# The projection of edge features, computed in the query steps of attention instead of the first pass

## The diff under test

The first pass no longer loads, projects and stores the edge features. Attention loads the transposed edge features itself, in a ring of eight buffers, and TensorE projects each unit in its query step, into the second bank of the PSUM tile that holds the projected query; VectorE multiplies from there. The ring of reset masks grows from four to eight, and its refill waits for the scan and no longer for the product. Of the source rows' statistics, the first part is 15 units and no longer 25, computed by VectorE in every second query step and no longer behind the steps; the other units are spread two to a main step as before. In the first pass GpSimd gathers 14 tiles of destination rows and no longer 18.

```diff
@@ -101,7 +101,6 @@
     h_tab = [nc.dram_tensor(f"h{i}_table", (N_NODES + E_PAD, C), F32).ap() for i in (1, 2)] + [out]
     q_row = nc.dram_tensor("q_row", (1, E_PAD), F32).ap()
     goes_on_row = nc.dram_tensor("goes_on", (1, E_PAD), F32).ap()
-    e_rows = nc.dram_tensor("e_rows", (EDGE_UNITS * P, J * C), F32).ap()
 
     def dense_rows(table, first=0):
 
@@ -201,7 +200,7 @@
                     wait(pool, dst_got[u % DST_RING], 16 * J * (u // DST_RING))
                 gather(dst_h, x, dst_safe, dst_got[u % DST_RING], (t,))
 
-        EARLY_GATHERS, EARLY_DST = 9, 18
+        EARLY_GATHERS, EARLY_DST = 9, 14
 
         with phase() as st:
             w_t_sb = sb("w_t_sb", [C, ROUNDS, C], stack=st)
@@ -381,9 +380,8 @@
 
 
 
-        ASK_RING, E_RING, X_RING = 8, 4, 16
+        ASK_RING, X_RING = 8, 16
         STATS_EVERY, STATS_LAG = 4, 12
-        E_SLOTS = [len(range(k, EDGE_UNITS, E_RING)) for k in range(E_RING)]
         ASK_EVERY = 4
 
         with phase() as st:
@@ -402,12 +400,6 @@
             q_loaded = [sem(f"q_loaded{k}", st) for k in range(ASK_RING)]
             side_ones, sided, parted, ordered, counted, decoded, counts_out, counts_turned = (
                 sem(n, st) for n in ("side_ones", "sided", "parted", "ordered", "counted", "decoded", "counts_out", "counts_turned"))
-            e_t = [sb(f"e_t{k}", [C + 1, U], stack=st) for k in range(E_RING)]
-            e_out = [sb(f"e_out{k}", [P, J * C], stack=st) for k in range(E_RING)]
-            e_ps = [st.enter_context(nc.psum_tensor(f"e_ps{k}", [P, 512], F32)) for k in range(2)]
-            e_loaded = [sem(f"e_loaded{k}", st) for k in range(E_RING)]
-            e_stored = [sem(f"e_stored{k}", st) for k in range(E_RING)]
-            e_projected, e_copied = sem("e_projected", st), sem("e_copied", st)
             block = st.enter_context(nc.Block())
 
             @block.sync
@@ -451,17 +443,9 @@
                     nc.tensor.matmul(count[0:EDGE_UNITS, 0:U], unit_column[:, EDGE_UNITS - 1 - v:2 * EDGE_UNITS - 1 - v], order[v % 2][:],
                                      start=v == 0, stop=v == EDGE_UNITS - 1).then_inc(counted, 1)
 
-                def project(v):
-                    pe.wait_ge(e_loaded[v % E_RING], 16 * (v // E_RING + 1))
-                    wait(pe, e_copied, v)
-                    for j in range(J):
-                        last = nc.tensor.matmul(e_ps[v % 2][:, C * j:C * (j + 1)], e_t[v % E_RING][:, P * j:P * (j + 1)], w_e_sb[:], start=True, stop=True)
-                    last.then_inc(e_projected, 1)
-
                 pe.wait_ge(side_ones, 1)
                 for v in range(EDGE_UNITS):
                     compare(v)
-                    project(v)
                     if v:
                         add_up(v - 1)
                 add_up(EDGE_UNITS - 1)
@@ -476,9 +460,6 @@
                 for slot in range(ASK_RING):
                     last = nc.vector.memset(side[slot][:], 1.0)
                 last.then_inc(side_ones, 1)
-                for k in range(E_RING):
-                    last = nc.vector.memset(e_t[k][C:C + 1, :], 1.0)
-                last.then_inc(e_copied, 1)
                 for u in range(DENSE_UNITS):
                     slot = u % X_RING
                     dve.wait_ge(x_loaded[slot // 2], 16 * (u // X_RING + 1))
@@ -543,21 +524,6 @@
 
             @block.scalar
             def _(act):
-                def load_edges(v):
-                    if v < EDGE_UNITS:
-                        act.dma_start(e_t[v % E_RING][0:C, :], edge_t[:, v * U:(v + 1) * U]).then_inc(e_loaded[v % E_RING], 16)
-
-                def edges_out(v):
-                    act.wait_ge(e_projected, v + 1)
-                    wait(act, e_stored[v % E_RING], 16 * (v // E_RING))
-                    nc.scalar.copy(e_out[v % E_RING][:], e_ps[v % 2][:, 0:J * C]).then_inc(e_copied, 1)
-                    load_edges(v + E_RING)
-                    act.wait_ge(e_copied, v + 2)
-                    act.dma_start(e_rows[v * P:(v + 1) * P, :], e_out[v % E_RING][:]).then_inc(e_stored[v % E_RING], 16)
-
-                act.wait_ge(e_copied, 1)
-                for v in range(E_RING):
-                    load_edges(v)
                 def take_sides(v):
                     if v < EDGE_UNITS:
                         act.wait_ge(q_loaded[v % ASK_RING], 32 * (v // ASK_RING + 1))
@@ -565,13 +531,10 @@
 
                 for v in range(3):
                     take_sides(v)
-                for v in range(EDGE_UNITS):
-                    edges_out(v)
-                    take_sides(v + 3)
+                for v in range(3, EDGE_UNITS):
+                    take_sides(v)
                 act.wait_ge(x_step, MOMENT_STEPS)
                 nc.scalar.activation(x_moment[:, DELTA], x_moment[:, VAR], ACTF.Sqrt).then_inc(x_rooted, 1)
-                for k in range(E_RING):
-                    act.wait_ge(e_stored[k], 16 * E_SLOTS[k])
 
             @block.gpsimd
             def _(pool):
@@ -819,7 +782,7 @@
                         wait(pool, added[slot], q.adds_before[slot])
 
                 for p in range(all1.padded() // 2):
-                    gather_destinations(pool, min(EARLY_DST + 13 * p // 8, E_TILES), min(EARLY_DST + 13 * (p + 1) // 8, E_TILES))
+                    gather_destinations(pool, min(EARLY_DST + 14 * p // 8, E_TILES), min(EARLY_DST + 14 * (p + 1) // 8, E_TILES))
                     add_pair(all1, 2 * p)
                 all_stored(all2)
                 gather(src_h, h1, src_row, got_h[0])
@@ -1169,14 +1132,14 @@
             def ring(what, shape):
                 return [sb(f"att_{what}{k}", shape, stack=st) for k in range(RING)]
 
-            NORM_RING = 4
+            NORM_RING, BACK_RING = 4, 8
             NORM_AHEAD = NORM_RING - 1
 
             src_stats, src_moment = sb("att_src_stats", [P, E_TILES, 6], stack=st), sb("att_src_moment", [P, 5, E_TILES], stack=st)
             dst_stats, dst_moment = sb("att_dst_stats", [P, E_TILES, 6], stack=st), sb("att_dst_moment", [P, 5, E_TILES], stack=st)
             goes_on = ring("goes_on", [M_COLS, U])
-            e = [sb(f"att_e{k}", [P, J * C], stack=st) for k in range(NORM_RING)]
-            goes_back = [sb(f"att_goes_back{k}", [C, U + 1], stack=st) for k in range(NORM_RING)]
+            e_t = [sb(f"att_e_t{k}", [C + 1, U], stack=st) for k in range(BACK_RING)]
+            goes_back = [sb(f"att_goes_back{k}", [C, U + 1], stack=st) for k in range(BACK_RING)]
             q_all = sb("att_q_all", [P, E_TILES, C], stack=st)
             no_later = sb("att_no_later", [C, 1], stack=st)
             small = sb("att_small", [P, 1], stack=st)
@@ -1201,16 +1164,16 @@
                 return projs[u % 2][:, b, 0:tiles * KV].rearrange("p (j c) -> p j c", j=tiles)[:, :, first:first + C]
 
             in_loaded = [sem(f"att_in_loaded{k}", st) for k in range(RING)]
-            back_loaded = [sem(f"att_back_loaded{k}", st) for k in range(NORM_RING)]
-            e_in = [sem(f"att_e_in{k}", st) for k in range(NORM_RING)]
+            back_loaded = [sem(f"att_back_loaded{k}", st) for k in range(BACK_RING)]
+            e_in = [sem(f"att_e_in{k}", st) for k in range(BACK_RING)]
             BACK_ORDER = list(range(EDGE_UNITS - 1, -1, -1))
             BACK_STARTS, BACK_ENDS = (0, 8), (8, EDGE_UNITS)
-            SRC_STARTS, SRC_ENDS = (0, 25), (25, EDGE_UNITS)
+            SRC_STARTS, SRC_ENDS = (0, 15), (15, EDGE_UNITS)
             BACK_STEPS, SRC_STEPS = MOMENT_STEPS + 13, MOMENT_STEPS + 12
-            names = ("dst_seen", "src_seen", "back_step", "moment_step", "d_normed", "d_turned", "scanned_back", "q_projected", "q_copied", "query_made",
+            names = ("dst_seen", "src_seen", "back_step", "moment_step", "d_normed", "d_turned", "scanned_back", "q_projected", "e_projected", "q_copied", "query_made",
                      "s_normed", "s_turned", "s_t_ready", "projected", "kq_done", "score_summed", "clipped", "weights_ready", "msg_ready",
                      "summed", "carried", "back_done", "z_added", "z_inverted", "mix_done", "mixed", "ones_ready")
-            (dst_seen, src_seen, back_step, moment_step, d_normed, d_turned, scanned_back, q_projected, q_copied, query_made,
+            (dst_seen, src_seen, back_step, moment_step, d_normed, d_turned, scanned_back, q_projected, e_projected, q_copied, query_made,
              s_normed, s_turned, s_t_ready, projected, kq_done, score_summed, clipped, weights_ready, msg_ready,
              summed, carried, back_done, z_added, z_inverted, mix_done, mixed, ones_ready) = (sem(f"att_{n}", st) for n in names)
             block = st.enter_context(nc.Block())
@@ -1224,19 +1187,26 @@
 
                 def load_back(n):
                     if n < EDGE_UNITS:
-                        v = BACK_ORDER[n]
+                        v, slot = BACK_ORDER[n], n % BACK_RING
                         cols = min(U + 1, E_PAD - v * U)
```

(49 more changed lines are left out.)

## What the kernel has to compute

```python
h = relu(layernorm(x)); x = x + gnn(h)          # 3 GRU rounds, weights[i]
h = relu(layernorm(x)); x = x + attention(h, edge_attr_96)

def gnn(x):                                      # 3 rounds
    for i in range(3):
        m = x @ weight[i]
        agg = segment_sum(m[src], dst, 50000)
        x = gru_cell(agg, x, w_ih, w_hh, b_ih, b_hh)
    return x

def attention(x, edge_attr):                     # 8 heads of 12
    Q_h, K_h, V_h = x @ Wq + bq, x @ Wk + bk, x @ Wv + bv
    E = edge_attr @ We + be                      # [12500, 8, 12]
    score = K_h[src] * Q_h[dst] / sqrt(12) * E
    score = exp(clip(score.sum(-1, keepdims=True), -5, 5))
    wV = segment_sum(V_h[src] * score, dst); Z = segment_sum(score, dst)
    return wV / (Z + 1e-6)
```

## Where the time went without the edit

| | |
|---|---|
| time, median of 3 runs | 1610.95 us (1605.19 to 1612.19) |
| time of the profiled execution | 1608.73 us |
| its span | 1607.0 us |
| mean granted TensorE clock | 0.899 |
| TensorE busy | 1392.3 us (87%) |
| VectorE busy | 1338.3 us (83%) |
| ScalarE busy | 920.9 us (57%) |
| GpSimd busy | 738.1 us (46%) |
| first statistics of x start, last ones of the gathered sources start | 22.9 us, 159.7 us |
| first backward scan starts, last product with edge features starts | 1325.6 us, 1412.9 us |

### Profiler output for the unedited kernel

The page is one execution under the profiler, slowest core; times in us unless marked ns, Lnnn a source line. Parts: engine busy times, 40 slices in busy tenths (PEclk is TensorE's granted clock), DMA queues, the critical chain, the costliest instruction groups (busy, mean ns, idle before and its releaser), DMA issues. The chain is left out here.

```text
span 1607.0 us, 26446 instructions
## 1 busy us (share of the span) xinstructions
PE 1392.3 (87%) x6450; PEld 1042.3 (65%) x6450; DVE 1338.3 (83%) x3198; ACT 920.9 (57%) x1996; POOL 738.1 (46%) x735
## 2 busy tenths in 40 slices
PE   3988699999899999999999999999999917936673
PEld 2544577776677777777777777777677715725552
DVE  4878699999878899999977899988878858558884
ACT  1222699999888677777633476666633314623441
POOL 6776277774100067720000068787610037755675
PEclk9966799999999999999999999999999965557875
DMA  6997499999722266654533499999973234611220
GB/s 186 308 304 225 143 250 256 256 258 241 170 67 82 94 188 203 202 181 167 181 119 122 155 290 327 324 326 325 310 200 111 75 109 115 166 41 45 66 64 24
DMA packets 158760, 292.34 MB, mean 182 GB/s; under 512 B 26635, under 2 KB 51463, under 8 KB 158669
## 3 DMA queue, kind: packets, MB, share of 16 engines
q1 hardware_dynamic: 111187, 214.16, 40.0%
q0 software_dynamic: 38016, 66.89, 21.1%
q10 hardware_dynamic: 9466, 10.27, 2.2%
HBM read 171.18 MB, written 121.02 MB: 182 GB/s over the span
## 5 line engine op out<-in xcount | busy, mean ns | idle before, releaser
L875 PE MATMUL gates<-w_h,h_t 97*128 97x288 f32 x2952 | 841.7, 410 | 7.4 <-DVE n L1039 6.1
L875 PEld LDWEIGHTS gates<-w_h,h_t 97*128 97x128 f32 x2952 | 522.9, 190 | 125.7 <-DVE n L1039 16.9
L941 ACT ACTIVATE rz<-gates 128x576 f32<-128x576 f32 x492 | 317.0, 644 | 290.4 <-PE gates L879 176.3
L184 POOL DMA_INDIRECT src_h<-h_table,src_row x198 | 217.6, 1099 | 402.2 <-issue 401.9
L1039 DVE TENSOR_TENSOR n<-gates,rz 128x288 f32<-128x288 f32 x492 | 221.5, 450 | 112.6 <-ACT rz L941 89.4
L889 ACT ACTIVATE h_t<-turn 96x384 f32<-96x384 f32 x492 | 234.5, 477 | 9.9 <-PE turn L844 9.7
L896 ACT ACTIVATE n<-n 128x576 f32<-128x576 f32 (+1 forms) x249 | 167.9, 674 | 49.4 <-DVE n L1054 46.1
L879 PE MATMUL gates<-w_f,agg_t 97*128 97x288 f32 x594 | 193.6, 408 | 0.0
L844 PE MATMUL turn<-ident,rows_a 128*96 128x128 f32 x1083 | 178.8, 273 | 15.0 <-issue 13.4
L1074 DVE TENSOR_TENSOR diff<-rz,diff 128x576 f32<-128x576 f32 (+1 forms) x249 | 183.7, 738 | 0.0
L844 PEld LDWEIGHTS turn<-ident,rows_a 128*96 128x96 f32 x1083 | 126.4, 126 | 87.1 <-issue 38.2
(11 more groups left out here) (170 smaller groups left out, 1683.1 us busy)
## 6 DMA issues: line engine op xcount, KB each, us to landing
h_table<-n SPq DMA_DIRECT2D x162, 288.0 KB, 2.9
rows_a<-h_table SPq DMA_DIRECT2D x162, 288.0 KB
x_rows<-in_x SPq DMA_DIRECT2D x65, 288.0 KB
rows_a<-in_x SPq DMA_DIRECT2D x65, 288.0 KB
h_table<-diff POOLq DMA_DIRECT2D x65, 288.0 KB, 6.1
rows_b<-in_x SPq DMA_DIRECT2D x65, 288.0 KB
out<-n SPq DMA_DIRECT2D x65, 288.0 KB, 7.5
out<-diff POOLq DMA_DIRECT2D x65, 288.0 KB, 7.3
```

Of the source, the lines that this page charges most:

```text
L184: nc.gpsimd.indirect_dma_start(dest[:, t], None, table, bass.IndirectOffsetOnAxis(ap=idx[:, t:t + 1], axis=0)).then_inc(done, 16)
L875: last = nc.tensor.matmul(gates[par][:, j, 0:G3], h_t[par][:, P * j:P * (j + 1)], w_h[:], start=True, stop=True)
L941: nc.scalar.activation(rz[:, s.slot(k)], gates[(s.first + k) % 2][:, :, C:G3], ACTF.Sigmoid).then_inc(rz_ready, 1)
```

## Measured

The edit cost 0.52% of the run time.

| | before | changed |
|---|---|---|
| time, median | 1607.69 us (7 runs, 1605.19 to 1612.19) | 1617.0 us (7 runs, 1615.55 to 1619.21) |
| ratio to before | | 1.0052, 95% interval 1.0037 to 1.0068 |
| span of the profiled execution | 1607.0 us | 1614.4 us |
| mean granted TensorE clock | 0.899 | 0.890 |

What follows compares the result with a forecast made beforehand. Transfers bound the first pass before, VectorE and GpSimd's gathers after; TensorE at the lower clock bounds the query steps. Terms -22 + 39 - 12 + 5 = +10 us gave 1621 us, range 1578 to 1636.

Steps and rivals of the forecast that it cites:

- The first pass: First pass: without the edge features' 32 us of transfer, mostly the wait for x goes: -22 us.
- GpSimd's part: First pass: gathers at 33 in 40 us, about 137 us for 113, bound the pass together with VectorE.
- the transfers bounded the pass before: First pass before the change: transfers are the limit, busy the whole stretch at 300 GB/s.
- shorter waits for TensorE's comparisons: First pass: VectorE idles 12.1 us for the comparisons before; little of this was credited as gain.
- The query steps: Attention's query steps: about 3.8 us of TensorE each, 126 us for 33 against 87 before: +39 us.
- the price of a projection: Query steps: the edge projection has the query projection's shape and adds 1.55 us of TensorE per step.
- the deeper rings: Query steps: they only hide waits that no longer set the step; no separate size given.
- The clock stayed low: Query steps: TensorE's clock should stay low, having run at 0.50 before though busy 18.5 of 20 us.
- The prediction's rival: Query steps: gapless TensorE gets full clock, step roughly 2.2 us, mask waits gone, about 1575 us; faster given 0.34.
- The prediction's own reason: Query steps: added matmuls are as short as those at 0.50; attention's wider ones got 0.76 at 72% busy.
- The statistics: Source statistics: 12.0 us leave the path behind the steps, ten units return in main steps: -12 and +5 us.

## Review

### Why the prediction was right, and where its terms were off

The forecast was 1621 us, 10 us over before; measured were 1617.0 us, 9.3 us over a before of 1607.69. The direction and the mechanism in the query steps held, but two large terms were off, by +12.8 and -15.3 us, and their errors cancelled. That the sum came out within 4 us is luck.

**The main cause.** The kernel got slower because the query steps are bound by TensorE at its lower clock, and the edge projection adds to it there. In the changed kernel TensorE was busy 84.07 of 88 us of those steps, at a granted clock of 0.50, and a step took 3.15 us; with the projection alone put back into the first pass a step without gaps at the same clock took 1.87 us. The steps went from 87.3 to 111.0 us, and attention's start took 3.3 us more. What the first pass gave back, 9.2 us, and the statistics' move, 7.1 us net, did not pay for it. With the projection put back and the rest of the change kept, the steps took 69.7 us and the kernel 1583.06 us, 0.9844 of before. So the move costs 34 us net: against that kernel, the changed one has steps 41.3 us longer and a start of attention 3.3 us longer, and gets 8.9 us back in the first pass. The move hid a gain of 25 us that the other parts make. Most of it is in the steps: in the kernel before, scans waited 24.7 us for their reset masks, and with the rings of eight and the projection put back none did.

**The first pass was forecast at -22 us and gave -9.2.** The step that failed is GpSimd's part: the length of its gathers, and its tail at the barrier, which was put at nothing. That the transfers bounded the pass before was right: with the 9.7 MB gone, VectorE waited 6.4 us for rows of x and no longer 23.1, and was done at 144.1 us and no longer at 167.4. That is 23.4 us earlier, near the 22 forecast, though 7.3 us of it came from shorter waits for TensorE's comparisons (12.1 to 4.8 us), which the prediction put at little. It also named GpSimd's gathers as a next bound, but took them at 113 times 40/33 us, 137 us. They run 1.25 us apart, not 1.21, begin only at 4 us, pause 3.4 us at the first barrier, and one took 3.04 us, so they ended at 150.6 us. Then 9.4 us more went by until the barrier opened. The first pass of before could not show that, since there VectorE ended last; but at attention's barrier the kernel before already had such a tail, of 5.4 us from the end of GpSimd's last gather to the opening at 1312.4 us, with VectorE idle for 11.9 us:

```profile
1306.11 0.94 POOL L684 DMA_INDIRECT src_h<-out,src_row  x1 [0.30 <-issue]
1313.07 0.94 POOL L684 DMA_INDIRECT src_h<-out,src_row  x1 [6.02 <-POOLq L145]
```

With 12 of the early gathers moved into the next stage alone, that stage started 15.5 us earlier, 24.7 us before its start in the kernel before, and the kernel took 1603.81 us, 13.2 us less. So VectorE's gain was there, and GpSimd held it back.

**The query steps were forecast at +39 us and gave +23.7.** The step that failed is the price of a projection, 1.55 us, read as one piece of the chain of before. In the kernel before, TensorE had to wait for the scan ahead of the projection, so the projection's first weight load could not run under the transposes. TensorE's weight loads of before show the wait of 0.38 us, while the transposes' loads start 0.21 us before the transposes' own record at 1369.99 us:

```profile
1368.61 1.35 PEld L1281 LDWEIGHTS att_proj<-w_q_sb,att_hd_t 97*128 97x128 f32 x6 [0.38 <-DVE att_hd_t L1491]
1369.78 0.63 PEld L1274 LDWEIGHTS att_turn<-ident,att_hd 128*96 128x96 f32 x3
```

A first load that is not hidden would explain what the 1.55 us have too much, some 0.3 us, which is what one load of the six takes (0.29 to 0.34 us); this is read from the rows and was not tried. On a TensorE without gaps a projection costs 1.23 to 1.28 us, and with the edge projection issued twice a step grew by 1.27 us. At 3.15 us and no longer 3.8 (1.55 + 0.64 + 1.55 is 3.74, which the prediction rounded up), 33 steps make 104 us and not 126. In the first of them TensorE still waits 5.5 us for VectorE, which has the destination rows' statistics to make, and that brings them near the 111 us. That the deeper rings would not matter in these steps was right: with rings of four they took 111.3 us.

**The clock stayed low, as forecast.** The prediction's rival was that a TensorE without gaps is granted the full clock, with a step of 2.2 us and a time of about 1575 us. It was not granted: TensorE was busy 84.07 of 88 us at 0.50. With the columns of every projection matmul doubled, which changes nothing in the results, the clock of the same steps (1316 to 1406 us) was 1.00 from 1356 us on, a step 2.28 us and the kernel 1595.91 us, 21 us less. The low clock cost more than those 21 us, since the doubled columns have a price too: at 1.00 a record of 192 columns took 0.163 us, and one of 96 columns, with the projection put back, 0.123 us (six in the 0.74 us from 1373.83 to 1374.57). The step is near the rival's by chance only: TensorE set it, not VectorE and ScalarE. What was wrong in the rival is that the absence of gaps would do. The prediction's own reason, that the matmuls are short, is not the whole of it either: with the projection put back into the first pass, matmuls of the same 96 columns were granted 1.00 from 1368 us on. The Trainium skill, TensorE: Matmul & The Clock Gate, in Part 1 on the clock gate, gives half rate for an idle array and full rate for one that has been busy; by that rule alone the changed kernel's steps would have run at the full clock, and the trace, with 0.50 over those 88 us, disagrees.

**The statistics were forecast at -12 and +5 us and gave -12.7 and +5.6.** With them alone put back behind the steps the kernel took 1625.01 us, 8 us more, and the steps stayed at 111.0 us.

**A term that was missed.** Eight buffers of edge features need a row of ones each, 0.41 us on VectorE, ahead of attention's first statistics: +3.3 us. With four buffers attention's start was 1.9 us shorter.

What stays open: why the barrier opens 9.4 us after GpSimd's last gather; why the clock rose in the steps without the edge projection, after TensorE had worked at 0.50 from 1350 to 1368 us on matmuls of the same width; and how the gain of 25 us divides between the ring of masks, its refill and the clock. No run tried these.

### What to carry to other kernels

Before work is moved to another stage, look at that stage's busiest engine and its granted clock: a stretch that is 93% busy at 0.50 has no room, and work that shares a saturated transfer limit in one place can cost more there than the transfers did. Price a matmul group from records in a stretch without gaps, not from a piece of the chain, which may contain waits. And when a bound is taken away, find the engine that ends next, with its tail to the barrier, since it decides how much of the gain arrives. A change of several parts is best tried with each part undone: here one part hid the gain of the others.

### What the runs showed of the hardware that was not expected

- TensorE kept the lower clock (0.50, 1.2 GHz) through 88 us of float32 matmuls of 96 columns with transposes between, busy 84.07 us of them, and with the projection issued twice through 120 us, busy 117.35 us. With 192 columns in each projection matmul it was granted 1.00 from 1356 us on, and a step took 2.28 us and not 3.15 us. Without the edge projection, matmuls of the same 96 columns, with 3 transpose records in 9 and not in 15, ran at 0.50 up to 1368 us and mostly at 1.00 from there on (0.95 over the last 14 us).
- At 0.50 a record of 96 columns and a transpose took 0.213 us each; at 1.00 a record of 192 columns took 0.163 us, one of 96 columns 0.123 us and a transpose 0.11 us.
- From GpSimd's last gather of the first pass to the barrier's opening 9.4 us passed in the changed kernel (150.6 to 160.0 us), and 9.4 us in the four other kernels with the same 14 early gathers where GpSimd ended last. Where VectorE ended last, in the kernel before, with the projection put back and with two early gathers, the barrier opened 1.1 to 1.2 us behind it. With two early gathers that was 8.8 us behind GpSimd's last, so its tail is not always 9.4 us.
